# Two per-position 16 x 16 mixing layers on eight cores: tables and ring turned so that the matrices lie innermost, row tables shared between two engines

## The chip, the cores and the metric

The kernel runs on all 8 cores of one Trainium2 chip, each with its own eighth of the columns of x. Nothing is exchanged between cores. The time is that of the slowest core, in device microseconds. Besides its matrix engine TensorE (PE), a core has VectorE (DVE), ScalarE (ACT), GpSimd (POOL) and SyncE (SP), which here only issues DMAs.

## The reference

x has the shape (1, 16, 2048, 2048): 16 channels m at each of 2048 rows t and 2048 columns s. A layer is, at each position,

    out[:, t, s] = x[:, t, s] @ (w + I)
                 + rank-2 product of qw1, qw2 at row t    + diagonal qdd at row t
                 + rank-2 product of kw1, kw2 at column s + diagonal kdd at column s

so each row t has a 16 x 16 matrix Q(t) = w + I + (outer products) + diag, each column s has a 16 x 16 matrix K(s), and the position gets x (Q(t) + K(s)). Two such layers follow one another, with factors of their own. All is 32-bit float.

## The kernel before

A core has 256 columns and 2048 rows. It works on four tiles of 128 rows per (channel, half, lane) group by 128 columns; 4 lanes of rows sit beside the 16 channels and the 2 halves on the 128 partitions. With `E = 8` lanes in two sets of 4, and two blocks of columns, the tiles are (set 0, block 0), (set 0, block 1), (set 1, block 1), (set 1, block 0).

A tile goes through four phases: `k0` (columns, layer 0), `q0` (rows, layer 0), `q1` (rows, layer 1), `k1` (columns, layer 1). k0 multiplies the x in `outer` and writes `inner`; q0 multiplies the x in `outer` too and adds to `inner`; q1 and k1 do the same from `inner` back to `outer`. A phase has 32 groups of 4 matrices (`UNITS`), each with one 64 x 64 matmul per half of the partitions; the trace shows two instructions for each matmul. The list `rounds` fixes the order by hand: k0 of tile 0 alone, then for each tile q0 beside q1 (q1 three groups behind), then k1 beside k0 of the next tile (one behind), and k1 of the last tile alone. A stage with q0 and q1 is called a row stage here, one with k1 and k0 a mixed column stage. Streams "own" (k0, q0) and "swap" (q1, k1) use opposite quadrants of PE, so four matmuls run together.

PE writes 7 PSUM banks in turn. ScalarE copies the products of k0 and q1 out (line 543), VectorE adds those of q0 and k1 (line 514). PE waits for the bank of seven groups before, and q1 waits for the q0 group it reads.

PE's weights are not the 16 x 16 matrices themselves but those spread over the 4 lanes: 64 x 64 with zeros off the lane. The ring of each stream holds two steps of 16 matrices (`STEP`). A spread is one VectorE instruction (`spread_all`, line 483) or four ScalarE copies, one per lane (line 530). VectorE spreads every own step and the even steps of the swap stream, ScalarE the odd ones. The spread for a step is issued after the first group of the step before (`next_spreads`).

The tables: `q_table` (both layers, 128 rows) and `k_table` (both layers, 128 columns). They are made from the factors in items (`make`, lines 287 to 306): products, sum, diagonal, for rows the base w + I too, entries. VectorE makes three of the first four steps of k0 directly (`first`) and the four `piece` items, each a share of a block's column matrices for one layer. SP saves a piece to DRAM (`save`, line 372) and loads it back four times broadcast into `k_table` (`load_columns`, line 379, two parts for each phase). GpSimd makes one `first` item and all 32 `rows` items: 16 for lane set 0 (built[pool] 2 to 17) and 16 for lane set 1. A spread waits for the item or the load that fills its table (`table_wait`).

SP's queue is one list by hand: factors, x chunks (512 KB, 16 per tile), base, saves and loads for the opening; then for each tile the loads of k1's table (if the block is new), factors of row items mixed with the first six chunks of the next tile's x (the others wait for room in `outer`, which the tiles share in part), the next tile's k0 table, and stores paced by k1.

Of the kernel before, what the change touches and what calls it, by code (L numbers as in the profile page):

```python
# [5 lines left out]
ALU = mybir.AluOpType  # L6
# [35 lines left out]
DIRECT = 4  # L42
MAKES = {4: 3, 12: 4, 16: 5, 20: 6}
EARLY_CHUNKS = 4
# [9 lines left out]
def build(nc, x, base, q_factors, k_factors, out):  # L54
# [56 lines left out]
    def first_matrix(tile, ph, s):  # L111
        return SIDE - STEP * (s + 1) if backwards(tile, ph) else STEP * s

    items = {
        "dve": [("first", 0), ("piece", (0, 0)), ("first", 2), ("first", 3)] + [
            ("piece", (layer, bl)) for layer, bl in ((1, 0), (0, 1), (1, 1))],
        "pool": [("first", 1)] + [("rows", (s, layer, r)) for s in range(LANE_SETS) for r in range(STEPS)
                                  for layer in range(LAYERS)],
    }

    with ExitStack() as ctx:
# [20 lines left out]
        sizes = {"factors": DEPTHS["dve"] * STEP * FACTORS, "diag": STEP * M, "pieces": 2 * STEP * M, "ident": P}  # L142
# [6 lines left out]
        pieces = early_part("pieces").rearrange("p (i r n) -> p i r n", i=2, r=STEP)  # L149
        factors = {"dve": early_part("factors").rearrange("p (i r f) -> p i r f", i=DEPTHS["dve"], r=STEP), "pool": pool_factors}  # L150
        dve_diag = early_part("diag").rearrange("p (r n) -> p r n", r=STEP)
# [43 lines left out]
        def piece_at(i):  # L195

            return sum(kind == "piece" for kind, _ in items["dve"][:i])

        def built_by(b, kind, what):
            return built[b], items[b].index((kind, what)) + 1  # L200
# [34 lines left out]
        def table_wait(eng, tile, ph, s):  # L235
            if ph[0] == "q":
                eng.wait_ge(*built_by("pool", "rows", (TILES[tile][0], LAYER[ph], s)))
            elif (tile, ph) == (0, "k0") and s < DIRECT:
                eng.wait_ge(*built_by("pool" if s == 1 else "dve", "first", s))
            else:  # L240
                part = first_matrix(tile, ph, s) * 2 // SIDE
                direct = (LAYER[ph], part) == (0, 0)
                eng.wait_ge(k_loaded[LAYER[ph]][part], (k_loads(tile) - direct) * 16)

        def table_of(tile, ph, s):
            first = first_matrix(tile, ph, s)
            return (q_table if ph[0] == "q" else k_table)[:, LAYER[ph], first:first + STEP, :]
# [7 lines left out]
        def spread_all(stream, at, of_e):  # L255
            shape = [P, STEP, M, LANES]
            return (ring[stream][:, at % RINGS, :, :, :],
                    table_of(*streams[stream][at]).rearrange("p j (n o) -> p j n o", o=1).broadcast_to(shape),
                    of_e[:, :].rearrange("p (a b e) -> p a b e", a=1, b=1).broadcast_to(shape), ALU.mult)
# [6 lines left out]
        def make(eng, b, i):  # L266
# [7 lines left out]
            if kind == "first":  # L274
                entries = k_table[:, 0, what * STEP:(what + 1) * STEP, :]
            elif kind == "piece":
                entries = pieces[:, piece_at(i) % 2, :, :]
            else:
                lanes, layer, r = what
                entries = q_table[:, layer, r * STEP:(r + 1) * STEP, :]  # L280


            diag, rest = (entries, second[:, :, 0, :]) if b == "pool" else (dve_diag, entries)
# [4 lines left out]
            if kind == "piece" and piece_at(i) >= 2:  # L288
                eng.wait_ge(saved[piece_at(i) - 2], 32)
            if kind == "rows" and lanes:  # L290
# [3 lines left out]
            eng.tensor_tensor(diag, same[:, :].rearrange("p (o n) -> p o n", o=1).broadcast_to([P, STEP, M]),  # L294
                              of_diag, ALU.mult).then_inc(multiplied_out[b], 1)
            eng.wait_ge(multiplied_out[b], i * 2 + 1)
            eng.tensor_tensor(rest, second[:, :, 0, :], second[:, :, 1, :], ALU.add).then_inc(summed[b], 1)  # L297
            if kind == "rows":
                eng.wait_ge(base_ready, 1)
                eng.wait_ge(multiplied_out[b], i * 2 + 2)  # L300
                eng.tensor_tensor(diag, diag, base_sb[:, layer, :].rearrange("p (o n) -> p o n", o=1).broadcast_to(  # L301
                    [P, STEP, M]), ALU.add).then_inc(summed[b], 1)
                sums += 1
            eng.wait_ge(multiplied_out[b], i * 2 + 2)
            eng.wait_ge(summed[b], sums + 1)
            eng.tensor_tensor(entries, rest, diag, ALU.add).then_inc(built[b], 1)  # L306
# [24 lines left out]

        @block.sync
        def _(sp):
# [6 lines left out]
            def load_x(tile, c):  # L340
# [6 lines left out]
                if tile == 1 and c >= CHUNKS - EARLY_CHUNKS:  # L347
                    for n in range(LAYERS * BLOCKS):
                        sp.wait_ge(saved[n], 32)
# [17 lines left out]
            def save(n):  # L367
                i = next(i for i, o in enumerate(items["dve"]) if o[0] == "piece" and piece_at(i) == n)
                layer, bl = items["dve"][i][1]
                sp.wait_ge(built["dve"], i + 1)  # L370
                for half in range(HALVES):
                    sp.dma_start(columns[layer, bl, half].rearrange("m (s f) -> (m s) f", s=E),
# [273 lines left out]
```

## Time and profile before

| | |
|---|---|
| median of 3 runs (lowest to highest) | 433.68 us (433.16 to 435.61) |
| the profiled execution | 428.93 us |
| its span, slowest core (all cores) | 427.1 us (416.7 to 427.1) |
| PE, PE weight load busy | 75%, 70% |
| VectorE, ScalarE, GpSimd busy | 68%, 51%, 30% |
| moved by DMA | 86.58 MB, mean 203 GB/s |

The span runs from the first to the last instruction of a core. Busy shares are averages over stages with different limits. Row stages run from 62 to 107.5, 160 to 201.5, 254 to 298 and 346.5 to 387.5 us on the slowest core.

### The profile page before, as it was taken

Reading aid. Unit: us, or ns where it says so; the run is one execution under the profiler, and the core shown is the slowest. Engines: PE = TensorE matmul, PEld = TensorE weight load, DVE = VectorE, ACT = ScalarE, POOL = GpSimd, SP = SyncE. Lnnn points to the kernel's source line nnn. Section 1 sums busy time; section 2 is a strip of 40 time slices with the busy share of each in tenths; the row PEclk is TensorE's granted clock in tenths of the full one; section 3 lists DMA queues with packets and bytes.
Section 4 is the critical chain, followed back from the end, with each engine's and each line's share of the span. In section 5 each row is a group of like instructions: output and inputs, shape, how many; then the busy total and the mean of one; then the engine's idle time right before and its main releaser. Section 6 shows DMA issues by size and latency. Waiting matters only on the chain.

```text
span 427.1 us, 18250 instructions; the slowest of 8 cores (416.7 to 427.1 us)
## 1 busy us (share of the span) xinstructions
PE 320.8 (75%) x8248; PEld 300.8 (70%) x8248; DVE 290.9 (68%) x386; ACT 216.5 (51%) x386; POOL 126.0 (30%) x170
## 2 busy tenths in 40 slices
PE   7575789767975877987946669399956796989990
PEld 7565688656874776977845568398845685879990
DVE  4726449647864749696965469478975775987880
ACT  1233467455744534676843437367844544774420
POOL 2533778994000000999154367000000000000000
PEclk9989999898989869899999999989998998999997
DMA  7999995381599978554799997700699992003998
GB/s 152 251 244 263 293 320 143 121 243 61 128 285 306 308 215 236 147 159 130 188 309 312 300 334 231 228 5 3 156 288 313 301 270 66 4 3 85 250 249 209
DMA packets 84700, 86.58 MB, mean 203 GB/s; under 512 B 12560, under 2 KB 79120, under 8 KB 84624
## 3 DMA queue, kind: packets, MB, share of 16 engines
q1 hardware_dynamic: 83584, 85.14, 70.3%
q8 instruction: 65, 1.06, 1.0%
q10 hardware_dynamic: 1040, 0.29, 0.3%
q14 instruction: 11, 0.09, 0.1%
HBM read 50.81 MB, written 34.60 MB: 200 GB/s over the span
## 4 chain that ended last, share of the span: by engine, by line
PE 41%; DMA 19%; issue 13%; DVE 10%; SPq 7%; POOL 7%; ACT 1%; POOLq 0%; DVEq 0%
PE prod L587 41%; DMA outer<-x_tiles 9%; DMA pool_factors<-q_factors 5%; DVE ring_own L483 3%; SPq L363 3%; DVE inner L514 2%; POOL pool_factors L287 2%; DVE outer L514 2%; DMA out_tiles<-outer 2%; POOL q_table L301 2%; SPq L351 2%; POOL q_table L306 1%; DMA columns<-outer 1%; DMA outer<-k_factors 1%; POOL q_table L294 1%
## 5 line engine op out<-in xcount | busy, mean ns | idle before, releaser
L587 PE MATMUL prod<-outer,ring_own 64*64 64x128 f32 x4096 | 268.9, 284 | 53.8 <-issue 22.5
L587 PE MATMUL prod<-inner,ring_swap 64*64 64x128 f32 x4096 | 264.4, 283 | 40.4 <-DMA outer<-x_tiles 27.6
L587 PEld LDWEIGHTS prod<-outer,ring_own 64*64 64x64 f32 x4096 | 246.0, 139 | 64.6 <-issue 38.3
L587 PEld LDWEIGHTS prod<-inner,ring_swap 64*64 64x64 f32 x4096 | 244.8, 138 | 49.3 <-issue 34.5
L543 ACT ACTIVATE inner<-prod 128x512 f32<-128x512 f32 x128 | 75.4, 599 | 111.5 <-PE prod L587 111.3
L514 DVE TENSOR_TENSOR outer<-prod,outer 128x512 f32<-128x512 f32 x128 | 85.9, 688 | 60.2 <-PE prod L587 59.7
L514 DVE TENSOR_TENSOR inner<-prod,inner 128x512 f32<-128x512 f32 x128 | 83.8, 686 | 29.4 <-PE prod L587 28.5
L543 ACT ACTIVATE outer<-prod 128x512 f32<-128x512 f32 x128 | 73.6, 601 | 59.1 <-PE prod L587 58.9
L287 POOL TENSOR_TENSOR pool_factors<-pool_factors 128x512 f32<-128x512 f32 x33 | 35.1, 1063 | 133.2 <-DMA pool_factors<-q_factors 123.6
L483 DVE TENSOR_TENSOR ring_own<-k_table,mask 128x1024 f32<-128x1024 f32 x32 | 38.8, 1212 | 13.3 <-DMA k_table<-columns 7.4
L483 DVE TENSOR_TENSOR ring_own<-q_table,mask 128x1024 f32<-128x1024 f32 x32 | 38.8, 1212 | 9.7 <-POOL q_table L306 7.9
L530 ACT ACTIVATE ring_swap<-k_table,same_e 128x256 f32<-128x256 f32 x64 | 36.5, 726 | 14.5 <-PE prod L587 14.5
L530 ACT ACTIVATE ring_swap<-q_table,same_e 128x256 f32<-128x256 f32 x64 | 37.5, 754 | 8.6 <-POOL q_table L306 4.3
L297 POOL TENSOR_TENSOR pool_factors<-pool_factors 128x256 f32<-128x256 f32 x33 | 25.6, 776 | 0.0
L301 POOL TENSOR_TENSOR q_table<-q_table,base_sb 128x256 f32<-128x256 f32 x32 | 24.1, 754 | 0.0
L306 POOL TENSOR_TENSOR q_table<-pool_factors,q_table 128x256 f32<-128x256 f32 x32 | 22.3, 697 | 4.6
L294 POOL TENSOR_TENSOR q_table<-same_m,pool_factors 128x256 f32<-128x256 f32 x32 | 21.1, 659 | 0.0
L483 DVE TENSOR_TENSOR ring_swap<-q_table,mask 128x1024 f32<-128x1024 f32 x16 | 19.4, 1212 | 1.1 <-POOL q_table L306 1.0
L483 DVE TENSOR_TENSOR ring_swap<-k_table,mask 128x1024 f32<-128x1024 f32 x16 | 19.4, 1211 | 0.0
L287 DVE TENSOR_TENSOR outer<-outer 128x512 f32<-128x512 f32 x7 | 5.1, 724 | 7.7 <-DMA outer<-k_factors 7.7
L562 PE MATMUL prod<-outer 128*128 128x128 f32 x56 | 7.9, 312 | 1.5 <-POOL outer L464 1.5
L562 PEld LDWEIGHTS prod<-outer 128*128 128x128 f32 x56 | 7.7, 227 | 1.5 <-POOL outer L464 1.5
(22 smaller groups left out, 18.5 us busy)
## 6 DMA issues: line engine op xcount, KB each, us to landing
outer<-x_tiles SPq DMA_DIRECT2D x64, 512.0 KB, 7.8
out_tiles<-outer SPq DMA_DIRECT2D x128, 256.0 KB, 5.8
pool_factors<-q_factors SPq DMA_DIRECT2D x32, 280.0 KB, 6.9
k_table<-columns SPq DMA_DIRECT2D x11, 512.0 KB, 9.1
columns<-outer SPq DMA_DIRECT2D x8, 128.0 KB, 6.3
outer<-k_factors SPq DMA_DIRECT2D x6, 140.0 KB, 6.6
outer<-k_factors SPq DMA_DIRECT2D x3, 280.0 KB, 9.5
outer<-k_factors ACTq DMA_DIRECT2D x1, 280.0 KB, 4.9
```

What stands on the lines that cost most here:

```text
L287: eng.tensor_tensor(second, second, first, ALU.mult).then_inc(multiplied_out[b], 1)
L294: eng.tensor_tensor(diag, same[:, :].rearrange("p (o n) -> p o n", o=1).broadcast_to([P, STEP, M]), of_diag, ALU.mult).then_inc(multiplied ...
L297: eng.tensor_tensor(rest, second[:, :, 0, :], second[:, :, 1, :], ALU.add).then_inc(summed[b], 1)
L301: eng.tensor_tensor(diag, diag, base_sb[:, layer, :].rearrange("p (o n) -> p o n", o=1).broadcast_to([P, STEP, M]), ALU.add).then_inc(summ ...
L306: eng.tensor_tensor(entries, rest, diag, ALU.add).then_inc(built[b], 1)
L363: sp.dma_start(there[h * HALF:(h + 1) * HALF], outer[half * HALF:(half + 1) * HALF, first:first + CHUNK_PAIRS, :, :].rearrange("p a t w -> ...
L483: dve.tensor_tensor(*spread_all(stream, at, mask)).then_inc(filled[stream]["dve"], 1)
L514: dve.tensor_tensor(there, products(*group), there, ALU.add).then_inc(dve_evac, 1)
L530: last = act.activation(ring[stream][:, at % RINGS, :, :, e], table_of(*streams[stream][at]), ACT.Copy, scale=same_e[:, e:e + 1])
L543: act.activation(tile_of(*group), products(*group), ACT.Copy).then_inc(act_evac, 1)
L562: pe.matmul(prod[:, j % BANKS, 0, :], ident, ident, start=True, stop=True)
L587: last = pe.matmul(prod[there * HALF:(there + 1) * HALF, bank(*group), j, :], ring[stream][rows, at % RINGS, one - first_matrix(tile, ph, ...
```

## The change

The ring of each stream and both tables get the index of the matrix within its step as the innermost one. The ring goes from (step, n, lane) to (n, lane, step); a matmul's weights are then read with a stride of 16 words instead of in a run, and ScalarE's copy of a lane writes runs of 16 words instead of every fourth word. VectorE's spread writes 1024 contiguous words in both. `make` builds everything in its factor buffer and writes only the last result turned, into the table.

The sharing of the items changes. VectorE makes one `first`, one `piece` and four `rows` items (steps 0 and 3, both layers); GpSimd one `first`, the other twelve `rows` of lane set 0, then the other three pieces, then lane set 1. Pieces are built in `k_table[:, 1, piece]`, so loading layer 1's table for k1 of tile 0 waits for all four saves. Only two steps of k0 are made directly (`DIRECT`); steps 2 and 3 come from the saved piece. ScalarE's queue saves piece 0 and loads the k0 table of tile 0, after its evacuation of group 2; SP saves the other three behind the row items and the six first chunks of x of tile 1. ScalarE's four copies are issued as two pairs, after the first and the second group of a step (`SHARES`). The part of `outer` kept for early data shrinks from four chunks to three. VectorE no longer spreads swap step 1 early (that call did nothing, as step 1 is ScalarE's).

```diff
-DIRECT = 4
-MAKES = {4: 3, 12: 4, 16: 5, 20: 6}
-EARLY_CHUNKS = 4
+DIRECT = 2
+SHARES = {0: ((0, 1),), 1: ((2, 3),)}
+MAKES = {4: 2, 8: 3, 12: 4, 16: 5}
+EARLY_CHUNKS = 3
...
+    pieces = [(0, 0), (1, 0), (0, 1), (1, 1)]
+    by_vector = (0, 3)
     items = {
-        "dve": [("first", 0), ("piece", (0, 0)), ("first", 2), ("first", 3)] + [
-            ("piece", (layer, bl)) for layer, bl in ((1, 0), (0, 1), (1, 1))],
-        "pool": [("first", 1)] + [("rows", (s, layer, r)) for s in range(LANE_SETS) for r in range(STEPS)
-                                  for layer in range(LAYERS)],
+        "dve": [("first", 0), ("piece", (0, 0))] + [
+            ("rows", (0, layer, r)) for r in by_vector for layer in range(LAYERS)],
+        "pool": [("first", 1)] + [
+            ("rows", (0, layer, r)) for r in range(STEPS) if r not in by_vector for layer in range(LAYERS)] + [
+            ("piece", piece) for piece in pieces[1:]] + [
+            ("rows", (s, layer, r)) for s in range(1, LANE_SETS) for r in range(STEPS) for layer in range(LAYERS)],
     }
...
-        ring = {s: sb(f"ring_{s}", [P, RINGS, STEP, M, LANES]) for s in streams}
-        q_table = sb("q_table", [P, LAYERS, SIDE, M])
-        k_table = sb("k_table", [P, LAYERS, SIDE, M])
+        ring = {s: sb(f"ring_{s}", [P, RINGS, M, LANES, STEP]) for s in streams}
+        q_table = sb("q_table", [P, LAYERS, STEPS, M, STEP])
+        k_table = sb("k_table", [P, LAYERS, STEPS, M, STEP])
...
+            rest, diag = second[:, :, 0, :], second[:, :, 1, :]
...
+            eng.tensor_tensor(entries.rearrange("p n r -> p r n"), rest, diag, ALU.add).then_inc(built[b], 1)
...
+        def load_columns(eng, tile, ph, part, lo, hi):
+            layer, bl = LAYER[ph], TILES[tile][1]
+            eng.wait_ge(saved[pieces.index((layer, bl))], 32)
+            if (tile, ph) == (0, "k1"):
+                for n in range(len(pieces)):
+                    eng.wait_ge(saved[n], 32)
...
             load_x(0, 14)
             load_x(0, 15)
-            save(2)
-            load_factors(sp, "pool", 7)
-            save(3)
+            load_factors(sp, "pool", 8)
...
-            row_items = {0: (range(8, 17), range(0)), 1: (range(17, 25), range(25, 33))}
+            own_items = len(items["pool"]) - STEPS * LAYERS
+            row_items = {0: (range(9, own_items), range(own_items, own_items + 3)),
+                         1: (range(own_items + 3, own_items + 11), range(own_items + 11, len(items["pool"])))}
...
                     for n in range(sent, free):
                         load_x(tile + 1, coming[n])
+                    if tile == 0:
+                        for n in range(1, len(pieces)):
+                            save(sp, n)
+                        load_table(tile, "k1")
                     if new_table(tile + 1):
...
-            def spread(stream, at):
+            def spread(stream, at, lanes=range(LANES)):
                 if spreader(stream, at) == "act":
-                    ready_to_spread(act, stream, at)
-                    for e in range(LANES):
-                        last = act.activation(ring[stream][:, at % RINGS, :, :, e], table_of(*streams[stream][at]),
+                    if lanes[0] == 0:
+                        ready_to_spread(act, stream, at)
+                    for e in lanes:
+                        last = act.activation(ring[stream][:, at % RINGS, :, e, :], table_of(*streams[stream][at]),
                                               ACT.Copy, scale=same_e[:, e:e + 1])
...
+            save(act, 0)
...
+                        if group == (0, "k0", 2):
+                            load_columns(act, 0, "k0", 0, DIRECT, STEPS // 2)
+                            load_columns(act, 0, "k0", 1, STEPS // 2, STEPS)
...
-                                ring[stream][rows, at % RINGS, one - first_matrix(tile, ph, n // STEP_GROUPS), :, :]
+                                ring[stream][rows, at % RINGS, :, :, one - first_matrix(tile, ph, n // STEP_GROUPS)]
```

## Rows read from the trace of the kernel before

**Rows 1.** The page's first line: span, instructions, spread over the cores.
```profile
span 427.1 us, 18250 instructions; the slowest of 8 cores (416.7 to 427.1 us)
```

**Rows 2.** Windows by stage: length; busy us (instructions) per engine; PEclk, DMA share, GB/s.
```profile
11.00:62.00 51.00, 34.72 (x547) 32.45 (x549) 25.70 (x36) 20.19 (x35) 27.55 (x36) 0.97 1.03 273
62.00:107.50 45.50, 35.07 (x998) 32.66 (x995) 33.10 (x43) 25.22 (x46) 35.20 (x47) 0.92 0.48 147
...
160.00:201.50 41.50, 35.18 (x1023) 32.87 (x1020) 33.91 (x44) 26.24 (x49) 28.20 (x38) 0.96 0.60 173
...
298.00:346.50 48.50, 34.97 (x1034) 32.23 (x1032) 34.29 (x44) 26.98 (x49) 0.00 (x0) 0.96 0.90 267
346.50:387.50 41.00, 34.66 (x1027) 32.71 (x1024) 32.60 (x43) 26.36 (x48) 0.00 (x0) 0.96 0.19 50
387.50:417.00 29.50, 28.98 (x512) 28.73 (x508) 24.46 (x35) 9.62 (x17) 0.00 (x0) 1.00 0.84 216
```

**Rows 3.** Windows of eight rounds each, inside row stages: PE, PEld, DVE, ACT, POOL.
```profile
181.47:190.50 9.03, 7.70 (x259) 7.10 (x254) 8.55 (x12) 6.68 (x13) 8.46 (x12) 1.00 0.55 162
284.28:292.95 8.67, 7.69 (x268) 7.10 (x260) 8.37 (x13) 7.35 (x15) 0.00 (x0) 1.00 0.02 4
361.19:369.56 8.37, 7.95 (x277) 7.50 (x267) 8.28 (x13) 7.04 (x13) 0.00 (x0) 1.00 0.02 5
369.56:378.86 9.30, 7.69 (x256) 7.09 (x252) 8.46 (x13) 6.62 (x12) 0.00 (x0) 1.00 0.02 4
```

**Rows 4.** Waits, 61 to 108 us: who waited for whom, total us, times, longest.
```profile
DVE ring_own L483 <- POOL q_table L306: 7.9, 3, 3.4
ACT ring_swap L530 <- POOL q_table L306: 4.3, 1, 4.3
```

**Rows 5.** GpSimd in order of time: start, length, instruction, idle before it.
```profile
64.91 1.06 POOL L287 TENSOR_TENSOR pool_factors<-pool_factors 128x512 f32<-128x512 f32 x1 [1.51 <-DMA pool_factors<-q_factors]
...
97.39 1.05 POOL L287 TENSOR_TENSOR pool_factors<-pool_factors 128x512 f32<-128x512 f32 x1
...
100.59 0.70 POOL L306 TENSOR_TENSOR q_table<-pool_factors,q_table 128x256 f32<-128x256 f32 x1
```

**Rows 6.** Groups by line and shape: busy us, mean ns; idle before, releaser.
```profile
L543 ACT ACTIVATE outer<-prod 128x512 f32<-128x512 f32 x128 | 73.6, 601 | 59.1 <-PE prod L587 58.9
...
L483 DVE TENSOR_TENSOR ring_own<-q_table,mask 128x1024 f32<-128x1024 f32 x32 | 38.8, 1212 | 9.7 <-POOL q_table L306 7.9
L530 ACT ACTIVATE ring_swap<-q_table,same_e 128x256 f32<-128x256 f32 x64 | 37.5, 754 | 8.6 <-POOL q_table L306 4.3
...
L301 POOL TENSOR_TENSOR q_table<-q_table,base_sb 128x256 f32<-128x256 f32 x32 | 24.1, 754 | 0.0
L306 POOL TENSOR_TENSOR q_table<-pool_factors,q_table 128x256 f32<-128x256 f32 x32 | 22.3, 697 | 4.6
...
L287 DVE TENSOR_TENSOR outer<-outer 128x512 f32<-128x512 f32 x7 | 5.1, 724 | 7.7 <-DMA outer<-k_factors 7.7
L297 DVE TENSOR_TENSOR outer<-outer 128x256 f32<-128x256 f32 x4 | 3.1, 777 | 0.0
```

**Rows 7.** SP's queue in order of time: start, length, issues.
```profile
90.64 1.17 SPq L379 DMA_DIRECT2D k_table<-columns  x2
```

**Rows 8.** DMA issues from 347 to 352 us: KB each, median us to landing.
```profile
k_table<-columns SPq DMA_DIRECT2D x2, 512.0 KB, 7.3
```

**Rows 9.** VectorE in order of time, end of the first row stage.
```profile
101.12 1.21 DVE L483 TENSOR_TENSOR ring_own<-k_table,mask 128x1024 f32<-128x1024 f32 x1
...
108.50 0.69 DVE L514 TENSOR_TENSOR outer<-prod,outer 128x512 f32<-128x512 f32 x1 [1.81 <-PE prod L587]
```

**Rows 10.** DMA issues over the whole span: KB each, median us to landing.
```profile
k_table<-columns SPq DMA_DIRECT2D x11, 512.0 KB, 9.1
columns<-outer SPq DMA_DIRECT2D x8, 128.0 KB, 6.3
```

**Rows 11.** PE's weight loads in order of time, the warm-up.
```profile
1.52 7.74 PEld L562 LDWEIGHTS prod<-outer 128*128 128x128 f32 x56 [1.52 <-POOL outer L464]
```

More of the change, by code:

```diff
@@ L193, in wait_phase_spread, with built_by, piece_place @@
                 eng.wait_ge(*filled_by(stream, at))
-        def piece_at(i):
-            return sum(kind == "piece" for kind, _ in items["dve"][:i])
-        def built_by(b, kind, what):
+        def built_by(kind, what):
+            b = next(b for b in items if (kind, what) in items[b])
             return built[b], items[b].index((kind, what)) + 1
+        def piece_place(piece):
+            return k_table[:, 1, pieces.index(piece), :, :]
         def base_of(tile):
@@ L330, in load_factors, with save @@
                 eng.dma_start(there.rearrange("p r f -> p (r f)"), some).then_inc(loaded, 16)
+        def save(eng, n):
+            layer, bl = pieces[n]
+            eng.wait_ge(*built_by("piece", pieces[n]))
+            for half in range(HALVES):
+                eng.dma_start(columns[layer, bl, half].rearrange("m (s f) -> (m s) f", s=E),
+                             piece_place(pieces[n]).rearrange("p n r -> p (n r)")).then_inc(saved[n], 16)
+        def load_columns(eng, tile, ph, part, lo, hi):
[4 more added lines that the diff above has]
+                    eng.wait_ge(saved[n], 32)
+            some = columns[layer, bl].rearrange("h m f -> (h m) f")[:, lo * STEP * M:hi * STEP * M]
+            eng.dma_start(k_table[:, layer, lo:hi, :, :].rearrange("p s n r -> p (s n r)"),
+                         some.rearrange("p (o f) -> p o f", o=1).broadcast_to(
+                             [HALVES * M, LANES, (hi - lo) * STEP * M])).then_inc(k_loaded[layer][part], 16)
         @block.sync
@@ L347, in load_x @@
                 if tile == 1 and c >= CHUNKS - EARLY_CHUNKS:
-                    for n in range(LAYERS * BLOCKS):
-                        sp.wait_ge(saved[n], 32)
+                    sp.wait_ge(built["dve"], len(items["dve"]))
                 first = base_of(tile) + c * CHUNK_PAIRS
@@ L365, in store @@
                                      "p a t w -> p a (t w)")).then_inc(stored[c], 16)
[L367 to L372, printed above, removed]
-                                 pieces[:, n % 2, :, :].rearrange("p r n -> p (r n)")).then_inc(saved[n], 16)
-            def load_columns(tile, ph, part, lo, hi):
-                layer, bl = LAYER[ph], TILES[tile][1]
-                sp.wait_ge(saved[piece_at(items["dve"].index(("piece", (layer, bl))))], 32)
-                some = columns[layer, bl].rearrange("h m (r o) -> (h m) r o", o=M)[:, lo:hi]
-                sp.dma_start(k_table[:, layer, lo:hi, :].rearrange("p r n -> p (r n)"),
-                             some.rearrange("p r n -> p (r n)").rearrange("p (o f) -> p o f", o=1).broadcast_to(
-                                 [HALVES * M, LANES, (hi - lo) * M])).then_inc(k_loaded[layer][part], 16)
             def load_table(tile, ph):
                 for part in ((1, 0) if backwards(tile, ph) else (0, 1)):
-                    load_columns(tile, ph, part, part * SIDE // 2, (part + 1) * SIDE // 2)
+                    load_columns(sp, tile, ph, part, part * STEPS // 2, (part + 1) * STEPS // 2)
             load_factors(sp, "dve", 0)
@@ L389, in _ @@
             load_x(0, 0)
-            load_factors(sp, "dve", 2)
             load_x(0, 1)
             load_factors(sp, "pool", 1)
+            load_x(0, 2)
             for half in range(HALVES):
@@ L500, in _ @@
             spread("own", 1)
-            make(dve, "dve", 2)
             dve.wait_ge(base_loaded, 32)
@@ L543, in _ @@
                         act.activation(tile_of(*group), products(*group), ACT.Copy).then_inc(act_evac, 1)
-                for group in some:
-                    for stream, at in next_spreads(*group):
-                        spread(stream, at)
-                    if group == (0, "k0", GROUPS - 1):
+                        if group == (0, "k0", 2):
+                            load_columns(act, 0, "k0", 0, DIRECT, STEPS // 2)
+                            load_columns(act, 0, "k0", 1, STEPS // 2, STEPS)
+                for tile, ph, n in some:
+                    for stream, at in next_spreads(tile, ph, n - n % STEP_GROUPS):
+                        for lanes in SHARES.get(n % STEP_GROUPS, ()):
+                            spread(stream, at, lanes)
+                    if (tile, ph, n) == (0, "k0", GROUPS - 1):
                         spread("swap", 1)
```

91 lines of the change are left out of this document (39 added, 52 removed).

## The prediction

> **What bounds the kernel now.** I read the page first, then the busy time by stage, the waits of the first row stage, and the order of time around its end. The slowest core takes 427.1 us [rows 1] and its execution is timed at 428.93 us, so 1.8 us lie around the span; the median of the runs is 433.68 us, 4.75 us more. I work out a difference on the profiled span and take it off the median.
>
> No engine is busy all the time, and the stages have different limits [rows 2]. The opening column stage (11 to 62 us) moves 273 GB/s at a DMA share of 1.03: it waits for x. The mixed column stage quoted (48.5 us) has a share of 0.90: transfers again. The row stages (45.5, 41.5 and 41.0 us) have shares of 0.19 to 0.60 and run 64 groups in 35 rounds: here engines count. The closing column stage has PE busy 28.98 of 29.5 us.
>
> Inside a row stage the pace is VectorE's. Eight rounds took 9.03, 8.67, 8.37 and 9.30 us in four undisturbed stretches, mean 8.84, and VectorE was busy 8.28 to 8.55 of them [rows 3]. The stretch of 8.37 us has all but no idle VectorE, so it is the floor. PE alone needs less: in the closing stage, where a round is one group, 29.5 / 32 = 0.92 us, 7.4 us for eight.
>
> The first row stage is 4.0 us longer than the second (45.5 against 41.5). There VectorE's own-stream spreads waited 7.9 us for GpSimd's tables of rows, and ScalarE's 4.3 us [rows 4]. GpSimd makes an item every (97.39 - 64.91) / 8 = 4.06 us from 64.91 us on, and the seventeenth item (the last of the first lane set) ends at 101.3 us [rows 5].
>
> **Part 1, ScalarE's spreads.** Its copies of 256 elements write every fourth word and take 754 ns, while a copy of 512 elements takes 601 ns [rows 6]. So 256 elements written in runs take at most 601 and at least half of it, 300 ns. I take 400, nearer the lower end, since only the fixed part of the 601 stays whole. Four copies go from 3.0 us of separate time to 1.6, and are cut into two halves behind two evacuations. ScalarE is busy only 6.62 to 7.35 us of eight rounds [rows 3], so it is not the bound; what it costs is that four copies in one block hold back evacuations, PE loses its lead in the 7 banks, and VectorE then idles. At most that idle comes back: 8.84 - 8.37 = 0.47 us per eight rounds, 1.9 us a row stage, 0 to 5.7 us for the three later ones. I take three quarters, 4.2 us, because the cut leaves no block longer than about one evacuation's. In the column stages it is hidden behind DMA: 0. VectorE's spreads write the same 1024 elements contiguously before and after (1212 ns [rows 6]): no change. VectorE stays the bound, which caps this part.
>
> **Part 2, rows shared out.** VectorE makes four of the sixteen row items of the first lane set and gives away two firsts and three pieces. One of its items costs at most 724 ns and four operations of 777 [rows 6], 3.8 us; four are 15 us, as much as the five given away at 3.1. All of it lies in the opening stage, where VectorE is busy 25.70 of 51 us [rows 2], beside waits for x; without that cover the worst of it would be 5 us.
>
> GpSimd's last row becomes item 12, four items sooner: 101.3 - 4 x 4.06 = 85 us; the diff also loads one more item ahead of the last x, which gives about 81. The waits of [rows 4] would go. That is worth 4.0 us (the gap to the second row stage) to 7.9 us (the waits), **if nothing else is late.**
>
> **Part 3, what is late next.** The three remaining column pieces now come after item 12 on GpSimd. A piece lacks the addition of the base (754 ns [rows 6]), so takes some 3.3 us: 81 + 3 x 3.3 = 91 us. Only then SP saves the last one, and because the pieces lie in layer 1's own table, the first load for k1 waits for all four saves. Queued behind it on SP are the second part for k1 and the two for k0 of tile 1; that phase begins with part 1, the third load. Today the last of these is issued at 90.64 us [rows 7]. In a quiet stretch two such loads landed after 7.3 us [rows 8]; with 2 us of that as latency (my split) a load takes 2.65 us, and a save of 128 KB 2.5 us in all. Chain: 91 + 2.5 + 2 + 3 x 2.65 = **103.5 us**. With no latency in the 7.3 it is 91 + 2.5 + 11 = 104.5; with loads at the 273 GB/s of [rows 2], 1.9 us each, 101.
>
> VectorE asks for that table in order, at round 28 of the row stage: 62 + 28 x 8.84 / 8 = 93 us. It then stands until 103.5, and queued behind the wait are the evacuations of q0 29 to 31, for which q1 and PE wait. Today this very spread starts at 101.12 and the first k1 evacuation at 108.50, 7.4 us later [rows 9]. With PE done up to the block, I count 1.2 (spread) + 0.6 + 3 x 0.9 (q1 29 to 31) + 1 = 5.5 us: 109. Tables at 101 to 104.5 give 106.5 to 110, with the old 7.4 us up to 112, against 108.5. So of the 4 to 7.9 us I keep **1.5 us**, between the 2 gained by the cheap tables and 0 (ends: 2 gained, 3.5 lost). The stall moves from the rows to the columns' tables.
>
> **Part 4, the opening stage.** Bytes ahead of the last x: two firsts (560 KB), three pieces (420) and a save (256) go; four rows for VectorE (1120), one more for GpSimd (280) and 256 KB of table come. Net +0.42 MB, at 273 GB/s +1.5 us; the firsts come in small runs, of which up to 2 us may come back. Step 2 now needs a save and a load: medians of 6.3 and 9.1 us [rows 10], from about 13 us on, so it is ready between 20 and 28 us, while its x, the fifth chunk at (62 - 11) / 16 = 3.2 us each, comes at 24. PE needs 1.84 us a chunk and makes up 4 us within three or four chunks. ScalarE stands for the save with 7 banks free before PE. Sum: 0.5 lost (0.5 gained to 2.5 lost). Three row items of the second lane set move into the first mixed stage and out of the second, 0.84 MB or 3 us each way: 0.
>
> **Part 5, turned writes and weights.** GpSimd's last operation now writes one word in 16 (697 ns [rows 6]): from no change up to ScalarE's surcharge, (754 - 400) / 256 = 1.4 ns an element or 0.35 us, over eight items 0 to 2.8 us on the chain of part 3. I take none, nearer its slower pace per element. The weights of each matmul are read one word in 16; the trace has no such read. Its nearest: 56 loads of 128 contiguous columns with their multiplies took 7.74 us, 138 ns each [rows 11], so at most 1.1 ns a column, 69 ns for 64, where the closing stage gives a load 29.5 us / 256 = 115 ns. The surcharge of ScalarE's writes on top would make it 64 x 2.5 = 160 ns. Bounds: 0, and that. I take 0, since a load may grow by half unseen and ScalarE's row is of writes.
>
> The Trainium skill, Advanced Engine Details and Errata, section SBUF Cachelines, says that SBUF has lines of 16 bytes and that accesses which each touch another line are slower. By that rule ScalarE's spaced writes are slow today (the trace agrees: 754 ns against 601 for twice the elements), and every weight load becomes a slow one: it speaks against this change, and what it would give is the second rival.
>
> **Sum.** -4.2 (part 1) - 1.5 (parts 2, 3) + 0.5 (part 4) = -5.2 us: span 421.9, execution 423.7, median **428.5 us**.
>
> **Rivals.**
> *More comes off (0.14).* GpSimd's pieces end by 87 us and the tables land by 98, so all of [rows 4] goes: 4 to 7.9 us, with 5.7 of part 1 some 12 in all, 422. For it: SP has only two x chunks between. Against: 7.3 us for two loads even in a quiet stretch.
> *Spaced weights bind PE (0.14), slower.* It decides when a load passes 115 ns. At 160 ns a round of 8 loads per quadrant takes 1.28 us, eight 10.2 against 8.84: 6 us a row stage, 24 for four, and the closing stage 32 x 0.36 = 11.5; with part 1 lost some +35, 469. At 125 ns the closing stage gives +2.6, part 1 goes and the row stages give 1 each: +6. Its middle is near 446. For it: ScalarE's row. Against: the slack.
> *The table chain ends later than the rows did (0.10), slower.* GpSimd's dear writes (+2.8) put the third load at 106.5 and the first k1 evacuation at 112 to 114, 3.5 to 5.5 late; with part 1 at 0 and part 4 at +1.5 it is +6, 440. It decides from a table landing at 103 on.
> *Nothing shows (0.20).* VectorE's pace stays, one chain takes the other's place: within 2 us, 433. For it: in [rows 3] VectorE is busy 8.28 to 8.55 of 8.84.
>
> **How the numbers follow.** Forecast 0.42. About 0.5% (2.2 us) is what a measurement tells from no change. Faster 0.42 + 0.14 = 0.56; same 0.20; slower 0.14 + 0.10 = 0.24. The range, 420 to 441, holds the first rival and the third, and leaves out the worse half of the weights. The forecast's own is 425 to 431.
>
> **What would show it.** ScalarE's copies at 300 to 600 ns; a closing stage of still 29.5 us with weight loads as long as now; GpSimd's last row near 81 and its third piece near 91 us; VectorE's longest wait in the first row stage on the table's DMA, not on GpSimd; eight rounds near 8.5 us. Wrong if weight loads lengthen, or if the first k1 evacuation comes before 105 or after 111 us.

## The result: no gain shown, and about one per cent lost at most

| | before | changed |
|---|---|---|
| median of 12 runs each (lowest to highest) | 433.22 us (428.89 to 435.61) | 434.93 us (429.69 to 443.06) |
| ratio, 95% interval | | 1.010 (1.006 to 1.014) |
| the profiled execution | 428.93 us | 429.69 us |
| its span | 427.1 us | 427.9 us |
| PE, VectorE, ScalarE, GpSimd busy | 75, 68, 51, 30% | 78, 69, 47, 30% |

I had forecast 428.5 us, a ratio of 0.988. On two other chips the changed kernel gave 0.995 (0.991 to 1.000) and 1.010 (1.006 to 1.015), and on a third the kernel before, timed against itself, gave 1.014 (1.002 to 1.025). So one comparison can be off by 1%, whatever its interval says. By the medians of all runs the four are closer together: 1.004, 0.994 and 1.001 for the change, 1.003 for the kernel before against itself. What stands: 0.988 lies below every interval, and two of three timings put the change on the slow side. (Ratios, means and the table of stages below leave out disturbed executions, in which one half of the chip was slower or which took over 1.5% more than the fastest of their kernel; the medians leave none out.)

The page of the changed kernel: its first line, then groups with busy us, mean ns, idle before and releaser.

```profile
span 427.9 us, 18209 instructions; the slowest of 8 cores (418.8 to 427.9 us)
...
L592 PEld LDWEIGHTS prod<-inner,ring_swap 64*64 64x64 f32 x4096 | 259.7, 188 | 50.9 <-issue 29.8
...
L544 ACT ACTIVATE outer<-prod 128x512 f32<-128x512 f32 x128 | 75.3, 595 | 74.2 <-PE prod L592 74.0
...
L483 DVE TENSOR_TENSOR ring_own<-k_table,mask 128x1024 f32<-128x1024 f32 x32 | 38.7, 1211 | 18.3 <-DMA k_table<-columns 18.3
L483 DVE TENSOR_TENSOR ring_own<-q_table,mask 128x1024 f32<-128x1024 f32 x32 | 38.8, 1212 | 3.0 <-PE prod L592 3.0
...
L305 POOL TENSOR_TENSOR q_table<-pool_factors 128x256 f32<-128x256 f32 x28 | 21.8, 777 | 37.8 <-DVE ring_own L483 35.7
L529 ACT ACTIVATE ring_swap<-q_table,same_e 128x256 f32<-128x256 f32 x64 | 28.7, 501 | 0.0
```

Against [rows 6], ScalarE's copy went from 754 to 501 ns, VectorE's spread stayed at 1212, and GpSimd's last operation rose from 697 to 777. VectorE no longer waits 7.9 us for tables of rows; it waits 18.3 us for tables of columns. The weight loads of before, from its grouped lines, were shorter:

```profile
L587 PEld LDWEIGHTS prod<-inner,ring_swap 64*64 64x64 f32 x4096 | 244.8, 138 | 49.3 <-issue 34.5 <-ACT inner L543 13.6 <-ACT ring_swap L530 0.8
```

Windows by stage of the changed kernel, columns as in [rows 2]:

```profile
11.00:62.50 51.50, 36.42 (x550) 35.66 (x552) 28.73 (x35) 19.68 (x36) 35.97 (x44) 0.83 0.88 253
62.50:108.50 46.00, 37.34 (x1025) 36.01 (x1027) 32.78 (x44) 24.37 (x47) 24.62 (x31) 0.89 0.56 153
108.50:160.00 51.50, 40.45 (x1039) 38.36 (x1033) 35.02 (x46) 24.54 (x47) 5.73 (x7) 0.90 0.93 276
...
387.50:417.00 29.50, 29.50 (x524) 29.50 (x522) 23.94 (x34) 8.67 (x20) 0.00 (x0) 1.00 0.71 198
```

The first row stage is as long as before (46.0 and 45.5 us), though its old wait is gone. The opening ran at a mean granted clock of 0.83 where [rows 2] have 0.97.

One core is too noisy for terms of 1 us. So I took, in each profiled execution, the start of every stage (its first evacuation by VectorE) on all 8 cores, and averaged. Two profiled executions of before and two of the changed kernel, us:

| | start of row 1 | row 1 | mixed 1 | row 2 | mixed 2 | row 3 | mixed 3 | row 4 | closing |
|---|---|---|---|---|---|---|---|---|---|
| before | 63.1 | 47.6 | 51.1 | 42.0 | 53.9 | 43.8 | 49.8 | 38.9 | 28.7 |
| changed | 63.3 | 47.5 | 53.7 | 43.3 | 53.2 | 42.1 | 50.1 | 38.2 | 28.9 |
| difference | +0.2 | -0.1 | +2.6 | +1.3 | -0.7 | -1.7 | +0.3 | -0.7 | +0.2 |

The sum is +1.4 us where I had -5.2. A stage of the same kernel differs by up to 3.0 us between its two executions, so only the larger terms mean anything. The columns that miss are the later row stages (-1.1 together, forecast -4.2), the first one (-0.1, forecast -1.5) and the first mixed stage (+2.6, forecast 0).

A row stage has eight steps of four rounds. In the first row stage the first seven steps together fell from 39.7 to 34.1 us (mean of cores, same executions), and the eighth, in which VectorE waits for the table of columns, rose from 7.9 to 13.5. The shared rows gave 5.6 us and the late table took 5.5.

### The profile page after: what moved, and what is told of

Its sections match the earlier page's. It is cut to its first block, busy times and chain, and to the rows that moved or that the text cites. A ratio compares the mean times of both kernels' runs of the same rounds, so it can differ in the third digit from the quotient of the medians.

```text
span 427.9 us, 18209 instructions; the slowest of 8 cores (418.8 to 427.9 us)
## 1 busy us (share of the span) xinstructions
PE 333.2 (78%) x8248; PEld 319.7 (75%) x8248; DVE 295.1 (69%) x386; ACT 200.5 (47%) x386; POOL 126.6 (30%) x162
## 4 chain that ended last, share of the span: by engine, by line
PE 42%; DMA 18%; SPq 13%; POOL 10%; issue 9%; DVE 6%; ACT 0%; POOLq 0%
PE prod L592 42%; DMA outer<-x_tiles 8%; DMA out_tiles<-outer 6%; SPq L367 5%; SPq L317 4%; SPq L379 3%; POOL pool_factors L289 3%; DMA pool_factors<-q_factors 2%; DVE ring_own L483 2%; POOL pool_factors L291 2%; DVE outer L513 2%; POOL pool_factors L293 2%; POOL q_table L305 1%; POOL pool_factors L298 1%; DVE inner L513 1%
## 5 line engine op out<-in xcount | busy, mean ns | idle before, releaser
L592 PE MATMUL prod<-outer,ring_own 64*64 64x128 f32 x4096 | 278.1, 291 | 42.7 <-issue 24.2
L592 PE MATMUL prod<-inner,ring_swap 64*64 64x128 f32 x4096 | 273.9, 289 | 41.4 <-DMA outer<-x_tiles 24.3
L592 PEld LDWEIGHTS prod<-inner,ring_swap 64*64 64x64 f32 x4096 | 259.7, 188 | 50.9 <-issue 29.8
L592 PEld LDWEIGHTS prod<-outer,ring_own 64*64 64x64 f32 x4096 | 263.0, 189 | 46.5 <-issue 28.2
L544 ACT ACTIVATE outer<-prod 128x512 f32<-128x512 f32 x128 | 75.3, 595 | 74.2 <-PE prod L592 74.0
L483 DVE TENSOR_TENSOR ring_own<-k_table,mask 128x1024 f32<-128x1024 f32 x32 | 38.7, 1211 | 18.3 <-DMA k_table<-columns 18.3
L483 DVE TENSOR_TENSOR ring_own<-q_table,mask 128x1024 f32<-128x1024 f32 x32 | 38.8, 1212 | 3.0 <-PE prod L592 3.0
L529 ACT ACTIVATE ring_swap<-k_table,same_e 128x256 f32<-128x256 f32 x64 | 28.3, 499 | 16.3 <-PE prod L592 16.3
L305 POOL TENSOR_TENSOR q_table<-pool_factors 128x256 f32<-128x256 f32 x28 | 21.8, 777 | 37.8 <-DVE ring_own L483 35.7
L529 ACT ACTIVATE ring_swap<-q_table,same_e 128x256 f32<-128x256 f32 x64 | 28.7, 501 | 0.0
L298 POOL TENSOR_TENSOR pool_factors<-pool_factors,base_sb 128x256 f32<-128x256 f32 x28 | 19.9, 712 | 2.9 <-DVE base_sb L502 0.8
L293 POOL TENSOR_TENSOR pool_factors<-same_m,pool_factors 128x256 f32<-128x256 f32 x29 | 19.0, 656 | 2.3
L483 DVE TENSOR_TENSOR ring_swap<-k_table,mask 128x1024 f32<-128x1024 f32 x16 | 19.4, 1212 | 0.0
```

Source lines behind the costliest of these rows:

```text
L305: eng.tensor_tensor(entries.rearrange("p n r -> p r n"), rest, diag, ALU.add).then_inc(built[b], 1)
L483: dve.tensor_tensor(*spread_all(stream, at, mask)).then_inc(filled[stream]["dve"], 1)
L529: last = act.activation(ring[stream][:, at % RINGS, :, e, :], table_of(*streams[stream][at]), ACT.Copy, scale=same_e[:, e:e + 1])
L544: act.activation(tile_of(*group), products(*group), ACT.Copy).then_inc(act_evac, 1)
L592: last = pe.matmul(prod[there * HALF:(there + 1) * HALF, bank(*group), j, :], ring[stream][rows, at % RINGS, :, :, one - first_matrix(tile ...
```

## Experiments

Four sets, each on one chip with runs of before among its own; medians of about 12 runs unless said. Times of different sets don't compare.

**First set** (before: 439.50 us). The changed kernel again, and its two halves. Without an edit:

> The changed kernel once more, as the yardstick of this set. Measured so far at a ratio of 1.01 (1.0057 to 1.0142). If that difference is real it comes again at 1.005 to 1.015; if it came from what the clock did in those runs, at 1.00.

Measured 436.65 us, ratio 0.995 (0.991 to 1.000).

```diff
 # before, with the turn of ring and tables and the new order of make
-ring[stream][:, at % RINGS, :, :, e]
+ring[stream][:, at % RINGS, :, e, :]
```

> The kernel before with ring and tables turned and nothing of the order of work changed; ScalarE's four copies stay in one block. Theory W (spaced weights cost: a load that takes 189 ns instead of 139 delays every restart of PE and its slack is gone): slower, 1.005 to 1.015, that is +2 to +6 us. Theory O (order of work costs, the layout is free or helps): 0.985 to 1.000, since ScalarE's copies go from 754 to some 500 ns.

The edit takes over the new `make` too, which builds everything in its factor buffer, each operation waiting for the one before it. Measured 441.99 us over 6 runs, of which too few count for a ratio: inconclusive as a time. Its profile is of use. GpSimd's row item grew from 4.06 to 4.37 us, and row stage 1, which waits for these items, took 50.2 us against 47.6.

```diff
 # the changed kernel, with the turn taken back
-ring[stream][:, at % RINGS, :, e, :]
+ring[stream][:, at % RINGS, :, :, e]
```

> The changed kernel with ring and tables in the old layout: the sharing of items, the two pairs of copies, the opening and the saves as changed. Theory W: 0.99 to 1.00, the loss is gone. Theory O (the standing PE in the opening, the table chain at the end of the first row stage, row factors in the first mixed stage): 1.005 to 1.02.

Measured 437.15 us, ratio 0.996 (0.991 to 1.000), the same as e1: with the new schedule in place, the turn is worth nothing measurable.

```diff
-row_items = {0: (range(9, own_items), range(own_items, own_items + 3)),
-             1: (range(own_items + 3, own_items + 11), range(own_items + 11, len(items["pool"])))}
+row_items = {0: (range(9, own_items), range(0)),
+             1: (range(own_items, own_items + 8), range(own_items + 8, len(items["pool"])))}
```

> The changed kernel with the three row factors that it loads in the first mixed column stage moved back into the second row and mixed stages. If they are what costs there (0.84 MB, 1.5 us longer in the profiles): 0.995 to 1.005, the first mixed stage 50 to 51 us on the mean of the cores instead of 52.2. Theories W and O without this part: as the changed kernel, 1.005 to 1.015, and the second mixed stage 2 to 3 us longer.

Measured 438.47 us, ratio 0.997 (0.991 to 1.002). In its profile mixed stage 1 fell to 51.4 us, where the changed kernel has 52.2 and 55.2; the timed runs show no gain over e1.

**Second set** (before: 433.20 us), taking the change apart.

```diff
-SHARES = {0: ((0, 1),), 1: ((2, 3),)}
+SHARES = {0: ((0, 1, 2, 3),)}
```

> The changed kernel with ScalarE's four copies in one block behind the first evacuation, as before. If the block held PE back (the prediction's part 1), pairs of steps in undisturbed row stages go from 8.4 back towards 8.8 us and the time rises by 2 to 4 us. If the pace was VectorE's all along, pairs stay at 8.4 to 8.5 us and the time moves by less than 1 us.

Measured 432.73 us, 1.003 (0.999 to 1.008). Row stages 2 to 4 took 42.6, 41.8 and 38.3 us in its profile, the changed kernel's first 42.7, 41.8 and 38.5: cutting the block in two does nothing.

```diff
-            ("rows", (0, layer, r)) for r in range(STEPS) if r not in by_vector ...] + [
-            ("piece", piece) for piece in pieces[1:]] + [
+            ("rows", (0, layer, r)) for r in (1, 2, 4, 5) ...] + [("piece", piece) for piece in pieces[1:3]] + [
+            ("rows", (0, layer, r)) for r in (6, 7) ...] + [("piece", pieces[3])] + [
...
-            if (tile, ph) == (0, "k1"):
+            if (tile, ph, part) == (0, "k1", 0):     # wait for all four saves
```

SP saves and loads each piece right behind its item.

> The changed kernel with two column pieces made before GpSimd's last four row items, and only the part of layer 1's table in which the pieces lie waiting for all saves. If the late tables eat what the shared rows gave, VectorE's wait for the table at the end of the first row stage (3.7 us on the core shown, the last step 11.9 us on the mean of the cores) goes, that stage takes 42 to 44 us instead of 47.3, and the time falls by 2 to 5 us. Rival: the stage ends no sooner, since rows or PE's own gaps are late next: under 1 us.

Measured 429.93 us, 0.994 (0.989 to 1.000); row stage 1 42.3 us. SP's queue and the waits of 61 to 108 us in this kernel:

```profile
68.80 0.90 SPq L337 DMA_DIRECT2D columns<-k_table  x2
73.25 0.57 SPq L347 DMA_DIRECT2D k_table<-columns  x1
...
100.88 0.53 SPq L347 DMA_DIRECT2D k_table<-columns  x1
```
```profile
POOL pool_factors L291 <- DMA pool_factors<-q_factors: 8.9, 1, 8.9
PEld prod L599 <- issue: 8.8, 10, 3.4
DVE inner L520 <- PE prod L599: 8.6, 7, 3.5
```

No engine waits for a table any more on this core. Against f1 on the same chip, which differs besides only in the one block of copies, that is 4.2 us of row stage 1 (f1: 46.5 us; the changed kernel's two: 47.5) and 4.5 us of the time (means 428.6 and 433.1).

```diff
                     wait_phase_spread(sp, tile - 1, "k1")
+                    if tile == LAST:
+                        sp.wait_ge(*evac_wait((tile, "q0", 20)))
                     load_table(tile, "k1")
```

> The changed kernel with the two table loads of the last tile held back until 20 groups of its row stage are through. In each later row stage one step takes 6 to 8 us instead of 4, while those loads or x are on their way; PE then waits on nothing but its own sequencer. If its instructions come late because DMA queues are full, the second step of the last row stage goes from 6.1 to 6.7 us to under 5 and the time falls by 1 to 2 us. If PE's clock or anything else is the cause, nothing moves.

Measured 434.23 us, 1.005 (1.000 to 1.009). The second step of row stage 4, 6.1 us in the changed kernel, took 4.8; the seventh, beside which the loads now run, went from 3.8 to 5.2 and the last from 6.4 to 6.9; the stage stayed at 38.8 us (38.5 before the edit). The stall moved with the loads.

```diff
-DIRECT = 2
-MAKES = {4: 2, 8: 3, 12: 4, 16: 5}
+DIRECT = 4
+MAKES = {4: 3, 8: 4, 12: 5, 16: 6, 20: 7}
```

VectorE makes all of steps 2 and 3 again, beside its four rows.

> The changed kernel with four steps of k0 made directly again, so that step 2 doesn't wait for a save and a load. PE's one stand of 10.7 us in the opening goes and its half-clock time there falls from 16 to some 6 us. If that stand costs, the first row stage starts 1 to 2 us sooner and the time falls by as much; if x's transfers set the end of the opening, by nothing, or it rises by 1 us for the 560 KB more of factors.

Measured 440.58 us over 6 runs, 1.020 (1.015 to 1.026). Waits of 61 to 115 us, then SP's queue:

```profile
DVE ring_own L485 <- DMA k_table<-columns: 10.1, 1, 10.1
PE prod L594 <- DVE inner L516: 9.6, 1, 9.6
```
```profile
96.02 2.74 SPq L345 DMA_DIRECT2D k_table<-columns  x4
```

The stand of the opening is gone (row 1 starts at 61.9 us instead of 62.9), and row 1 grows to 51.5 us. The table chain ends later: SP issues the loads at 96.0 us (changed kernel: 92.2), and VectorE waits 10.1 us for them. The two firsts put back add two factor loads to SP's queue ahead of GpSimd's later ones; that this is the delay is argued, not tested.

**Third set** (before: 437.61 us), repeating the version that won.

> The kernel before once more, timed like the others and with a second profile. Ratio 0.995 to 1.005, which shows what the comparison can tell. Its stages on the mean of the cores: if the first profile was an ordinary one, 50.7 and 53.0 us for the first two mixed stages and 41.8 and 43.3 for the second and third row stage, within 1 us; if it was a lucky one, 1 to 2 us more, as in the turned kernels.

The kernel before itself, 6 runs: 439.06 us, 1.014 (1.002 to 1.025), where the medians are 0.3% apart. No theory of the kernel explains this; it is the size of what a comparison can invent.

> The kernel with two column pieces made earlier, with ring and tables in the old layout. Against the same kernel in the new layout (g3): theory W (spaced weights cost PE) says that this one is faster by 2 to 6 us; theory L (the layout pays, by ScalarE's shorter copies) slower by 2 to 4 us, with pairs of steps at 9.1 us instead of 8.4; neither, within 1.5 us.

Early tables without the turn: 433.82 us, 0.999 (0.994 to 1.003), 1.3 us above g3 by the medians and 0.6 by the means: neither theory W nor theory L. `make` keeps its new order here, but writes contiguously:

```profile
L307 POOL TENSOR_TENSOR q_table<-pool_factors 128x256 f32<-128x256 f32 x28 | 21.3, 762 | 39.7 <-DVE ring_own L490 37.6
```

> The kernel with two column pieces made earlier, again, beside g2 and g4. 0.990 to 0.997 as before; a first row stage of 42 to 43 us on the mean of the cores.

The second set's winner again: 432.48 us, 0.997 (0.992 to 1.003).

> The same with the three row factors moved out of the first mixed column stage. If they cost there what the profiles show (53.3 against some 51.4 us) and are not wanted back by the second, 1 to 2 us faster than g3; if a transfer just costs where it stands, the first mixed stage falls and the second rises by the same, and the time stays within 1 us.

That and the edit of e4: 433.55 us, 0.997 (0.991 to 1.003). Mixed stage 1 took 50.8 us in the profile, where the same kernel without that edit has 53.3 (f2), and the timed runs show nothing of it.

**Fourth set** (before: 437.23 us), the two causes then only argued. Both edits are made to the kernel before, and both leave out work that the result needs.

```diff
-                    for e in range(LANES):
+                    for e in range(LANES if at < 8 else 1):
```

> The kernel before, in which ScalarE spreads only lane 0 of each odd swap step from the first mixed stage on (one copy of 754 ns for four; the other three lanes keep an older step's weights). Theory A (my prediction's part 1: ScalarE's block of four copies costs row stages up to 0.47 us per two steps): the later three row stages lose 1.4 to 1.9 us each against the kernel before, undisturbed pairs of steps fall from 8.44 to about 8.0 us, total -4 to -6 us. Theory B (the copies are hidden; the pace is VectorE's, and what is over it are PE's own stops): pairs stay at 8.35 to 8.45 us, row stages within 0.5 us each, total within 1.5 us of before.

Measured 437.54 us, 1.005 (1.000 to 1.010). Row stages 2 to 4 took 41.9, 43.6 and 38.8 us (before 42.0, 43.8, 38.9). ScalarE's groups and four of VectorE's spreads in row stage 4:

```profile
L530 ACT ACTIVATE ring_swap<-q_table,same_e 128x256 f32<-128x256 f32 x28 | 18.7, 761 | 7.3 <-POOL q_table L306 7.3
L530 ACT ACTIVATE ring_swap<-k_table,same_e 128x256 f32<-128x256 f32 x16 | 11.9, 746 | 19.1 <-PE prod L587 19.1
```
```profile
371.83 1.21 DVE L483 TENSOR_TENSOR ring_own<-q_table,mask 128x1024 f32<-128x1024 f32 x1
375.54 1.21 DVE L483 TENSOR_TENSOR ring_own<-q_table,mask 128x1024 f32<-128x1024 f32 x1
...
380.19 1.21 DVE L483 TENSOR_TENSOR ring_own<-q_table,mask 128x1024 f32<-128x1024 f32 x1
...
389.51 1.21 DVE L483 TENSOR_TENSOR ring_own<-q_table,mask 128x1024 f32<-128x1024 f32 x1
```

380.19 - 371.83 = 8.36 us for two steps, with 44 copies instead of 128; [rows 3] have 8.37 for the same stretch with all of them. That was my floor, so it could not have fallen. The stretch behind it decides: 389.51 - 380.19 = 9.32 us, where [rows 3] have 9.30. The idle time that I meant to win back is all there without the copies. Theory A is out.

```diff
-            return tile == 0 or TILES[tile][1] != TILES[tile - 1][1]
+            return tile == 0 or (tile < LAST and TILES[tile][1] != TILES[tile - 1][1])
```

> The kernel before, with the four loads of the last tile's column tables left out (its k0 and k1 use the tables of tile 2). Theory S (PE stops in a later row stage because its next instructions come behind the table's packets): the step of 6 to 7 us in the second place of row stage 4 falls to 4.7 to 5.0, the stage from 39.0 to 36.5 to 37.5 us, total -1.5 to -3 us. Rival (the stops come with the place in the program, whatever is loaded): stage 4 keeps a step of 6 us or more and stays at 38.5 to 39.5 us.

Measured 433.34 us, 0.991 (0.986 to 0.997). Row stage 3 went from 43.8 to 41.4 us and row stage 4 from 38.9 to 37.2 (h1 on the same chip: 43.6 and 38.8), its second step from 7.0 to 5.1. The four steps behind that one stayed: 18.1 us, before 18.0. Waits in row stage 4, first of before, then of h2:

```profile
PEld prod L587 <- issue: 8.2, 9, 3.7
DVE inner L514 <- PE prod L587: 7.5, 7, 4.7
PE prod L587 <- issue: 5.6, 4, 3.6
```
```profile
PEld prod L587 <- issue: 4.4, 9, 1.0
DVE inner L514 <- PE prod L587: 3.5, 8, 1.4
PE prod L587 <- issue: 1.7, 4, 0.8
```

"issue" is time in which PE waits for nothing that the profile shows. With the loads its longest is 3.6 us, without them 0.8. The loads cause it. They carry no data that PE waits for then, so it is not a data wait. The one thing of PE's own that comes by DMA is its instructions; in before, the packets of that queue in the stretch in which PE stops:

```profile
q1 hardware_dynamic: 215, 0.75, 50.8%
q8 instruction: 1, 0.02, 1.2%
```

One packet of 16 KB among 215 of data between 352 and 357 us, where over the span 65 of them serve the kernel. That the late packet is what PE waits for is argued, not shown; that the loads make PE stop is shown.

> The changed kernel itself, a third time, beside a third before. If the change is worth nothing: ratio between 0.99 and 1.01 (0.9951 and 1.01 so far). If it is really slower by the 0.5 to 1% of the first timing: 1.005 or more. If the early row factors and the late tables cost what their stages lost (1 to 2 us): 1.002 to 1.005.

Measured 437.69 us over 6 runs, 1.010 (1.006 to 1.015). The mean core took 430.7 us where before took 427.7; in the first set the two took 429.0 and 429.3.

## Where the prediction went wrong, step by step

**Part 1, ScalarE's spreads: the step that failed.** The copies did become shorter, 754 to 501 ns (I took 400), and ScalarE's busy share fell by 4 points. But they held nothing back. I read the difference between the mean stretch (8.84 us) and the shortest (8.37) as PE's lead lost to ScalarE's block. h1 took 84 of the 128 copies away, and both the short stretch (8.36 us) and the long one (9.32) stayed. The term was -4.2 us; h1 puts it at -0.4, which is less than the 1.3 us by which the two executions of before differ in these three stages. The rows spoke against me: ScalarE was busy 6.62 us in the longest stretch and 7.35 in a short one, though an engine that binds is not idler where it takes longer. The waits of that stretch, 369.56 to 378.86 us in before, would have said it too:

```profile
ACT outer L543 <- PE prod L587: 2.6, 5, 1.5
PEld prod L587 <- issue: 2.1, 2, 1.1
```

ScalarE waits for PE and PE never for ScalarE; PE pauses by itself. Table loads are not the cause there: [rows 3] have 4 GB/s in that stretch, and h2 leaves these steps as they are. What makes PE pause in it stays open; h2 shows the cause of the larger stops in other steps only. (The first stretch of [rows 3], which I called undisturbed, moved 162 GB/s.) The later row stages of the changed kernel come to -1.1 us, with +1.3, -1.7 and -0.7 in turn; I have no cause for these three.

**Parts 2 and 3, the chains of row stage 1: mechanism right, gain mis-sized.** GpSimd, VectorE and SP in order of time, changed kernel:

```profile
78.19 0.76 POOL L305 TENSOR_TENSOR q_table<-pool_factors 128x256 f32<-128x256 f32 x1
...
89.11 0.75 POOL L305 TENSOR_TENSOR k_table<-pool_factors 128x256 f32<-128x256 f32 x1
```
```profile
82.65 8.04 SPq L335 DMA_DIRECT2D columns<-k_table  x6
92.23 3.79 SPq L345 DMA_DIRECT2D k_table<-columns  x4
```
```profile
100.75 1.22 DVE L483 TENSOR_TENSOR ring_own<-k_table,mask 128x1024 f32<-128x1024 f32 x1 [3.72 <-DMA k_table<-columns]
...
108.31 0.69 DVE L513 TENSOR_TENSOR outer<-prod,outer 128x512 f32<-128x512 f32 x1 [3.42 <-PE prod L592]
```

The last row of the set was done at 79.0 us (forecast 81), the third piece at 89.9 (91), the table at 100.8 (103.5), the first k1 evacuation came at 108.3 (109; [rows 9] 108.5). So one chain took the other's place, as forecast, and VectorE's longest wait is the table's. But of the 1.5 us that I kept, the stage means show nothing: 47.6 and 47.5 us. The table came 2.7 us before my time, and what follows it took 108.31 - 100.75 = 7.6 us where I had counted 5.5 and [rows 9] have 7.4. That term, short by 2.1 us, used up what the earlier table gave. f2 shows what the mechanism is worth with the table chain freed: 4 to 5 us.

**Part 4, the opening: near in sum, wrong inside; the paced factors mis-sized.** Row 1 starts 0.2 us later (forecast 0.5). That is luck, as the way there was another. VectorE's spread of step 2, the longest waits before 62 us, and ScalarE's save and load with KB and us to landing:

```profile
31.70 1.22 DVE L483 TENSOR_TENSOR ring_own<-k_table,mask 128x1024 f32<-128x1024 f32 x1 [14.54 <-DMA k_table<-columns]
```
```profile
DVE ring_own L483 <- DMA k_table<-columns: 14.5, 1, 14.5
PEld prod L592 <- DVE ring_own L483: 13.9, 3, 10.9
PE prod L592 <- DVE ring_own L483: 13.3, 3, 10.7
```
```profile
columns<-k_table ACTq DMA_DIRECT2D x2, 128.0 KB, 7.6
k_table<-columns ACTq DMA_DIRECT2D x1, 256.0 KB, 9.3
```

The table came at 31.7 us, not between 20 and 28: the save was issued at 13.5 us, the load only at 22.4, and it took 9.3 us. PE stood 10.7 us and made it up, in spite of a lower clock: between 11 us and row 1 it had the lower level of 1.2 GHz for 15 to 17 us (mean of cores, two executions), in before, h1 and h2 for 6 to 10 (four executions). PE had that much slack behind x. f4, which has no such stand, starts row 1 one microsecond earlier than f1 on the same chip.

The three row factors moved into mixed stage 1 I priced at 0 as 3 us there and 3 back. Over seven profiles that have them there the stage takes 52.2 to 55.2 us, over seven that don't 50.7 to 51.7. Mixed stage 2 gives 0.5 us back (53.5 against 54.0), so the step costs 1.5 to 2 us in the profiles. In timed runs, e4 and g4 against e1 and g3, taking them out gains nothing: the means are 1.1 and 0.2 us longer. That contradiction I leave open.

**Part 5: weights right in cost, wrong in size; the new `make` unpriced.** The load of 64 spaced columns takes 188 ns instead of 138, where I had read 69 for it today off the warm-up. My sign "wrong if weight loads lengthen" came true, and yet matmuls still start four in 110 ns in row stage 4, as before; the closing stage, where PE binds, went from 28.7 to 28.9 us. A load of 188 ns is above the 115 at which I let the second rival decide, but loads overlap (one after another, the 1027 of the first row stage would take 193 us, and it took 46.0), so 115 was no threshold. The Trainium skill, Advanced Engine Details and Errata, section SBUF Cachelines, calls accesses that each touch another 16-byte line slower; by that rule the copies get faster and the weight loads slower, and the trace agrees on both (754 to 501, 138 to 188 ns). GpSimd's last operation went from 697 to 777 ns and its row item from 4.06 to 4.4 us, but not by the turned write: g2, which writes contiguously, has 762 ns and 4.4 us. That leaves at most 15 ns for the write, and my 0 for it holds. The 0.35 us an item come with the new order of `make`, which I had not priced at all.

**Rivals and range.** The case nearest to what happened is "nothing shows" (0.20): VectorE's pace stays, one chain takes the other's place. Its first half is what h1 shows, its second what the trace shows. The median of 434.93 us is inside the range of 420 to 441, but the sign was missed: I gave 0.56 to faster.

**What beats both.** Early tables, 0.994 and 0.997 in two sets; the second interval holds 1, so over the kernel before it is a likely gain of some 0.4%, not a shown one; against the changed kernel with one block of copies (f1), on the same chip, it is 4.5 us faster. On the mean core it took 421.8 and 424.3 us where before took 424.1 and 428.2, but that measure, too, puts before against itself at 1.006.

## What to carry to other kernels

Before a gap between a mean and a best stretch is given to an engine, look whether that engine is busier in the long stretches and whether anything waits for it; if not, it is hardly the cause, and the quickest proof is to leave most of its work out. When one of two late chains is shortened, price the other in full, down to what follows its last wait, and look for the load that can be issued earlier rather than the item that can be made cheaper. Time the kernel before against itself before a difference of 1% is believed.

## What I had not expected of the hardware

- Table loads that PE does not wait for made it stand: leaving four loads of 512 KB out took 4.1 us off two row stages, and in the last of them PE's longest unexplained pause went from 3.6 to 0.8 us.
- Weight loads that grew by a third (138 to 188 ns) cost 0.2 us of a closing stage of 28.7.
- The same kernel, interleaved with itself on one chip, differed by 1.4% with an interval that excludes 1, while the medians of all runs were 0.3% apart.
